# Decays and scan states in two shared PSUM homes instead of separate ones

**Profiler page.** One profiled execution on the slowest core, in us unless ns is written; L12 is line 12 of the kernel. 1 busy time (PEld: TensorE's weight loads), 2 busy tenths in 40 slices (PEclk: granted clock), 3 DMA queues, 4 the chain that ended last, 5 costly groups with the idle time before them and its releaser, 6 DMA issues.

```text
span 766.4 us, 13730 instructions
## 1 busy us (share of the span) xinstructions
PE 633.9 (83%) x4852; PEld 519.2 (68%) x4852; DVE 662.9 (86%) x1053; ACT 525.4 (69%) x1130; POOL 602.7 (79%) x479
## 2 busy tenths in 40 slices
PE   4798776498899898998899889989899888356888
PEld 3577564287678676886688667867687767245776
DVE  4873899799998999899989999899989997999931
ACT  5875755767796678776886779668867686456441
POOL 0171898699998989898989899798989889778721
PEclk8699998689999999999999999999999999679999
DMA  9501679777876798497859787779759685967100
GB/s 361 179 1 28 162 167 196 166 181 172 179 186 153 162 209 195 105 223 168 184 122 206 158 182 173 164 166 199 189 126 205 148 188 117 215 152 148 25 29 28
DMA packets 42437, 121.06 MB, mean 158 GB/s; under 512 B 5888, under 2 KB 14848, under 8 KB 42368
## 3 DMA queue, kind: packets, MB, share of 16 engines
q0 software_dynamic: 18864, 68.69, 47.2%
q1 hardware_dynamic: 23504, 51.49, 21.3%
HBM read 47.03 MB, written 4.46 MB: 67 GB/s over the span
## 4 chain that ended last, share of the span: by engine, by line
PE 30%; DVE 25%; POOL 18%; issue 15%; ACT 9%; DMA 2%; DVEq 0%; POOLq 0%; ACTq 0%
PE work L398 23%; DVE states L915 16%; POOL shared L1108 9%; PE stat L398 5%; DVE shared L926 4%; POOL hid_lo L1092 4%; POOL shared L1121 3%; ACT decay L728 2%; DVE hid L885 2%; PE decay L398 1%; ACT q L746 1%; DMA shared<-shared 1%; ACT dt L716 1%; DVE centred L873 1%; ACT L716 1%
## 5 line engine op out<-in xcount | busy, mean ns | idle before, releaser
L398 PE MATMUL work<-x_hi,q 128*128 128x256 f16 x1408 | 322.1, 278 | 46.7 <-DVE hid L885 21.1
L1108 POOL TENSOR_TENSOR shared<-u,b_row 128x1024 f32<-128x1024 f32 x127 | 342.3, 2706 | 0.5
L398 PE MATMUL work<-x_lo,q 128*128 128x256 f16 x1408 | 321.5, 278 | 0.0
L915 DVE TENSOR_TENSOR_SCAN states<-decay,last_state,shared 128x256 f32<-128x256 f32 x448 | 304.7, 739 | 3.7 <-issue 1.0
L728 ACT ACTIVATE decay<-dt,a_neg 128x256 f32<-128x256 f32 x512 | 220.6, 467 | 79.7 <-DVE states L915 77.8
L1092 POOL TENSOR_TENSOR hid_lo<-hid,hid_hi 128x256 f16<-128x256 f32 x176 | 143.3, 1071 | 67.7 <-ACT hid_hi L691 67.6
L398 PEld LDWEIGHTS work<-x_hi,q 128*128 128x128 f16 x1408 | 140.1, 100 | 80.5 <-DVE hid L885 31.1
L398 PE MATMUL work<-hid_hi,q 128*128 128x256 f16 x693 | 154.6, 274 | 17.3 <-POOL hid_lo L1092 14.4
L926 DVE TENSOR_TENSOR shared<-states,c_row 128x1024 f32<-128x1024 f32 x128 | 155.9, 1218 | 2.0
L398 PE MATMUL work<-hid_lo,q 128*128 128x256 f16 x693 | 154.5, 274 | 0.0
L398 PEld LDWEIGHTS work<-x_lo,q 128*128 128x128 f16 x1408 | 140.3, 100 | 19.9
(11 more groups left out here) (101 smaller groups left out, 549.1 us busy)
## 6 DMA issues: line engine op xcount, KB each, us to landing
shared<-shared POOLq DMA_DIRECT2D x131, 512.0 KB, 6.0
b_row<-bc_dram SPq DMA_DIRECT2D x32, 512.0 KB, 5.0
c_row<-bc_dram SPq DMA_DIRECT2D x32, 512.0 KB, 5.3
x_in<-xT SPq DMA_DIRECT2D x8, 512.0 KB, 5.3
outT<-shared SPq DMA_DIRECT2D x7, 512.0 KB, 3.2
shared<-w1T SPq DMA_DIRECT2D x4, 704.0 KB, 6.7
shared<-w2T SPq DMA_DIRECT2D x4, 704.0 KB, 11.7
shared<-w3T SPq DMA_DIRECT2D x3, 768.0 KB, 13.4
```

What stands on the lines that cost most here:

```text
L398: return nc.tensor.matmul(out, lhsT, rhs, start=start, stop=stop)
L915: nc.vector.tensor_tensor_scan(out=states[:, k, :], data0=decay[pair][:, k % 2, :], data1=dbx[:, g % DBX_RING, k, :], initial=state, op0=A ...
L1108: nc.gpsimd.tensor_tensor(dbx[:, g % DBX_RING, :, :], u[:, par, :, :], bcast(b_row[:, group % 2, n % ROWS, :]), ALU.mult).then_inc(dbx_don ...
```

**Old kernel.**

- time, median of 3: 767.13 us
- time of the profiled execution: 768.23 us
- its span: 766.4 us
- VectorE busy: 662.9 us (86%)
- TensorE busy (matmul): 633.9 us (83%)
- GpSimd busy: 602.7 us (79%)
- ScalarE busy: 525.4 us (69%)
- busy from 355 to 450 us (95 us): VectorE 90.87, TensorE 85.68, GpSimd 84.84, ScalarE 71.47 us
- scans with an initial state from SBUF (L915): 448, 304.7 us busy, 3.7 us idle before them, mean 739 ns
- product with C (L926): 128, mean 1218 ns
- copy of the last column (L931): 112, median 152 ns
- decays (L728): 512, mean 467 ns; ScalarE idle before them for 79.7 us, 77.8 of it until a scan was done
- chain that ended last: TensorE 30%, VectorE 25%, GpSimd 18%, issue 15%, ScalarE 9%

**Computes.**

```python
dt = jax.nn.softplus(jnp.einsum('blr,dr->bld', dt_raw, W_dt) + b_dt)
a = -jnp.exp(A_log)
d_a = jnp.exp(dt[..., None] * a[None, None])                    # decays
dbx = dt[..., None] * b_ssm[:, :, None, :] * x[..., None]

def step(h, inp):
    da_t, dbx_t, c_t = inp
    h = da_t * h + dbx_t                                        # states
    y = jnp.einsum('bdn,bn->bd', h, c_t)
    return (h, y)
# scanned over 2048 tokens, for 16 states of each of 512 channels; then
return y + x * D_param
```

**Modification.** The two PSUM tiles for decays (two k-tiles each) and the tile for states (four k-tiles) become two tiles of four k-tiles, used in turn by the states g. ScalarE writes the decays of state g into tile g % 2, and each scan writes its result over the decays that it reads. ScalarE now waits, once per state, for the copy (in the last chunk the product) of state g - 2. VectorE's wait ahead of a state's first scan is now for the copy that wrote that state's initial value in the chunk before. The copy of the last column stays on VectorE. The uses of the old tiles outside the scan move to parts of the new ones.

```diff
-        decay = [pb(f"decay{i}", [P, 2, TC]) for i in range(2)]
-        states = pb("states", [P, KD, TC])
+        scanned = [pb(f"scanned{i}", [P, KD, TC]) for i in range(2)]
...
+        first_z = [scanned[0][:, 0:2, :], scanned[0][:, 2:4, :]]
...
-                if not (isinstance(g, int) and g == 0):
-                    act.wait_ge(scan_done, KD * (g - 1) + 2 * pair + 2)
+                if g >= 2 and pair == 0:
+                    act.wait_ge(state_saved if g - 2 < NS * (NC - 1) else prod_done, g - 1)
                 for j in range(2):
                     k = 2 * pair + j
-                    ins = nc.scalar.activation(decay[pair][:, j, :], dt[:, par, k, :], ACT.Exp,
+                    ins = nc.scalar.activation(scanned[g % 2][:, k, :], dt[:, par, k, :], ACT.Exp,
                                                scale=a_neg[:, k, n:n + 1])
...
-                if pair == 0 and last(c) and n > 0:
-                    dve.wait_ge(prod_done, g)
-                elif pair == 0 and g > 0:
-                    dve.wait_ge(state_saved, g)
                 dve.wait_ge(decay_done, 2 * g + pair + 1)
+                if pair == 0 and not first(c):
+                    dve.wait_ge(state_saved, g - NS + 1)
                 dve.wait_ge(first_dbx if g == 0 and pair == 0 else dbx_done, g + 1)
                 for k in range(2 * pair, 2 * pair + 2):
                     state = 0.0 if first(c) else last_state[:, n, k:k + 1]
-                    nc.vector.tensor_tensor_scan(out=states[:, k, :], data0=decay[pair][:, k % 2, :],
+                    nc.vector.tensor_tensor_scan(out=scanned[g % 2][:, k, :], data0=scanned[g % 2][:, k, :],
                                                  data1=dbx[:, g % DBX_RING, k, :], initial=state,
                                                  op0=ALU.mult, op1=ALU.add).then_inc(scan_done, 1)
...
-                nc.vector.tensor_tensor(prod_of(c, n), states[:, :, :], bcast(c_row[:, group % 2, n % ROWS, :]),
+                nc.vector.tensor_tensor(prod_of(c, n), scanned[g % 2][:, :, :], bcast(c_row[:, group % 2, n % ROWS, :]),
                                         ALU.mult).then_inc(prod_done, 1)
...
-                dve.wait_ge(scan_done, KD * (NS * c + n + 1))
-                nc.vector.tensor_copy(last_state[:, n, :], states[:, :, TC - 1]).then_inc(state_saved, 1)
+                g = NS * c + n
+                dve.wait_ge(scan_done, KD * (g + 1))
+                nc.vector.tensor_copy(last_state[:, n, :], scanned[g % 2][:, :, TC - 1]).then_inc(state_saved, 1)
```

More of the change, by code:

```diff
@@ L155, in macaron @@
         bc_dram = nc.dram_tensor("bc_dram", (2, BC, TC), F32, kind="Internal").ap()
-        decay = [pb(f"decay{i}", [P, 2, TC]) for i in range(2)]
-        states = pb("states", [P, KD, TC])
+        scanned = [pb(f"scanned{i}", [P, KD, TC]) for i in range(2)]
         work = [pb(f"work{i}", [P, 2, TC]) for i in range(3)]
         stat = pb("stat", [P, 2, TC])
-        gamma_bank = decay[0]
+        first_z = [scanned[0][:, 0:2, :], scanned[0][:, 2:4, :]]
+        gamma_bank = first_z[0]
         first_spread = square[1][:, 0, :]
-        LAST_BANKS = [work[2], work[0], work[1], decay[0]]
+        LAST_BANKS = [work[2], work[0], work[1], first_z[0]]
         w_loaded = [[sem(f"w{m}_{q}_loaded") for q in range(KD)] for m in range(3)]
@@ L285, in half_bank @@
         def half_bank(i, j):
-            return work[j] if i == 1 else decay[j]
+            return work[j] if i == 1 else first_z[j]
         def token_half(j):
@@ L525, in _ @@
                 ffn_down(0, 0, m)
-            ln_var_of(0, 2, decay[0])
+            ln_var_of(0, 2, first_z[0])
             ffn_down(0, 0, 2)
@@ L537, in _ @@
                 pe.wait_ge(half_centred, j + 1)
-                first_projection(states[0:BC, 0, :], wbc, j, bc_mm)
+                first_projection(scanned[1][0:BC, 0, :], wbc, j, bc_mm)
                 half_var_of(1, 0, j)
@@ L541, in _ @@
             first_projection(stat[:, 0, :], wx, 1, dt_raw_mm)
-            project_dt(0, 0, decay[0])
-            project_dt(0, 1, decay[1])
+            project_dt(0, 0, first_z[0])
+            project_dt(0, 1, first_z[1])
             pe.wait_ge(half_out, 2)
@@ L614, in _ @@
                 for k in range(KD):
-                    ins = mm((states if j else stat)[:, 0, token_half(j)], mean_w[:, :], xln[:, k, token_half(j)], k == 0, k == KD - 1)
+                    ins = mm((scanned[1] if j else stat)[:, 0, token_half(j)], mean_w[:, :], xln[:, k, token_half(j)], k == 0, k == KD - 1)
                 ins.then_inc(half_mean, 1)
@@ L781, in _ @@
             ln_square_of(0, 2)
-            ln_spread_of(0, 2, decay[0])
+            ln_spread_of(0, 2, first_z[0])
             ln_hi_of(0, 2, 0)
@@ L792, in _ @@
                 for m in range(2 * pair, 2 * pair + 2):
-                    nc.scalar.activation(dt[:, 0, m, :], decay[pair][:, m % 2, :], ACT.Softplus,
+                    nc.scalar.activation(dt[:, 0, m, :], first_z[pair][:, m % 2, :], ACT.Softplus,
                                          bias=bdt[:, m:m + 1]).then_inc(z_read, 1)
@@ L896, in half_centre @@
                 nc.vector.tensor_tensor(centred[i][:, :, token_half(j)], src[:, :, token_half(j)],
-                                        (states if i == 2 and j else stat)[:, 0, token_half(j)].unsqueeze(1).to_broadcast([P, KD, P]),
+                                        (scanned[1] if i == 2 and j else stat)[:, 0, token_half(j)].unsqueeze(1).to_broadcast([P, KD, P]),
                                         ALU.subtract).then_inc(half_centred, 1)
@@ L996, in _ @@
             residual(0, 0, 0, x2(0), x_in[:, 0, :, :])
-            normalise(0, 2, centred[0], decay[0])
+            normalise(0, 2, centred[0], first_z[0])
             residual(0, 0, 1, x2(0), x_in[:, 0, :, :])
@@ L1003, in _ @@
             dve.wait_ge(half_spread, 2)
-            nc.vector.tensor_tensor(bc_out[:, :], states[0:BC, 0, :], first_spread[0:BC, :], ALU.mult).then_inc(bc_read, 1)
+            nc.vector.tensor_tensor(bc_out[:, :], scanned[1][0:BC, 0, :], first_spread[0:BC, :], ALU.mult).then_inc(bc_read, 1)
             for j in range(2):
```

**Forecast.** The prediction took VectorE to bound the scan stages; 51 places at 0.12 us give 6.1 us, of which 4.6 us were taken to be left after longer waits for TensorE, arriving at 762.5 us, range 757.5 to 768.0.

**Effect.** About level: a run takes 0.47% less time than it did.

The changed kernel takes 764.87 us (median of 6, 762.98 to 765.43), the kernel before on the same chips 768.23 us (median of 6), 3.4 us more. The ratio is 0.9953, 95% interval 0.9937 to 0.9970; put on 768.23 us, the interval is a gain of 2.3 to 4.8 us.

What follows compares the result with a forecast made beforehand.

Steps and rivals of the forecast that it cites:

- wait of VectorE for itself: At 51 places where a state's first scan directly follows a copy or product, removing it gives 0.12 us each, 6.1 us.
- ScalarE's head start: In the scan stages, ScalarE writing decays a state ahead: off the path, only shortening VectorE waits of 4.1 and 3.5 us.
- VectorE bounds the scan stages: In the middle scan stages, 355 to 450 us, VectorE is busy 90.9 of 95 us, ScalarE about 72.
- Part is lost again: VectorE comes earlier to residuals that wait for TensorE (9.2 us in six chunks), leaving 4.6 of 6.1 us.
- The way to the other side: Scans in the same PSUM places might take 20 ns more, 10.2 us over 512 scans, giving 772.7 us; slower: chance 0.13.

**Why the prediction was right.**

The change made the kernel faster by 3.4 us (ratio 0.9953, 0.9937 to 0.9970), and the main cause is a wait of VectorE for itself that two homes for the states made needless. With this wait put back alone, and the rest of the change kept, the kernel took 768.35 us, 0.9999 of the time before; with ScalarE's head start taken away alone it kept the whole gain (764.98 us, 0.9953). In the two kernels that differ in this wait alone and were timed side by side, both without the head start, it is worth 4.2 us (769.22 and 764.98 us). The prediction, 762.5 us in a range of 757.5 to 768.0, named this cause. It took 4.6 us off 767.13 us, the median of three runs; the median of six is 768.23, so 1.1 of the 2.4 us by which its number is too low lies in the starting point, and the rest in a gain of 3.4 us instead of 4.6. The range also held the 767.13 us that it started from, so that the time fell into it proves little by itself.

- **VectorE bounds the scan stages.** It held: the stages from first to last product take 638.9 to 639.4 us in the three traces with the wait everywhere, and 635.6 and 634.7 us in the two without it, a mean of 639.2 against 635.1.
- **ScalarE's head start is not on the path.** It held for the time: ScalarE's idle time before the decays fell from 79.7 to 31.5 us, turned into other waits of ScalarE, and brought nothing measurable in the whole. It wasn't quite nothing in a middle chunk: between the kernels that differ in it alone the chunk is shorter by 0.1 us (82.2 to 82.1) and by 0.3 us (82.7 to 82.4). A tanh that VectorE waits for comes earlier (0.54 us of waiting become 0.25, and 0.53 become 0.21), but the residual's wait for TensorE grows (1.88 us to 2.16, and 1.85 to 2.04). The last chunk is longer with the head start in both pairs of traces (76.7 us against 75.8, and 77.3 against 76.5); with one trace of each kernel that isn't shown to be more than chance.
- **The wait for itself costs 0.12 us at each of 51 places, where a scan directly follows a copy of the last column or a product, 6.1 us.** It held nearly to the digit: the count of 51 is that of both traces, before and after, and the distances shrank by 5.97 us in sum. A scan directly behind a copy starts 0.07 us behind the copy's start instead of 0.19, and one behind a product 1.15 us instead of 1.26.
- **Part is lost again, 1.5 us of 6.1.** This is the term that came out too small, if one did. By the medians 2.6 us were lost (5.97 less 3.4); the interval of the ratio allows 1.2 to 3.7, so 1.5 lies inside it. From first to last product the means leave 1.9 us (5.97 less 4.1), and after the last product the wait for GpSimd's last sum grew by another 0.5 us (0.72 to 1.18). The prediction named one place of loss, the residual that waits for TensorE because VectorE comes earlier. In the middle chunks that was mostly the wrong place. There the residual's wait grew from 1.85 to 2.15 us, but with VectorE's own wait gone and the decays still held back it is 1.9 us; the rest of its growth comes with ScalarE's head start, by a way that no run shows. What grows with VectorE's own wait gone is the wait for a mean (0.27 to 0.39 us a chunk, 0.40 without the head start) and the wait for the inverse deviation (0.82 to 0.94, 0.95 without it). In the last chunk a residual waits 2.28 and 2.27 us in the two kernels without the wait, where it waited 0.73 to 0.74 in the three with it everywhere; but it waits only 0.94 us in the kernel with the wait in the first chunk alone, so that loss isn't fixed. Without the head start the loss is 1.7 us (5.96 us of distances less 4.2 us of time), close to the forecast of 1.5.
- **The way to the other side, a slower scan in place.** A scan that writes over its input was to cost perhaps 20 ns more. It didn't come: the scan takes 739 ns in place as it did between two tiles, and with both old waits put back the kernel with the new layout takes 1.0008 (0.9988 to 1.0027) of the time before.

The Trainium skill, page "VectorE: DVE Perf Modes", section "The DRAIN you can't avoid", says that the next operation doesn't start until the pipe has emptied, that one which isn't held starts earlier, and that a semaphore after each of eight copies costs nothing extra. The overlap of neighbours without a wait, some 0.08 us here, agrees with the second. The third doesn't carry over to a wait: scans, copies and products raise their semaphores in all kernels here, and what costs time is the wait for the end of the operation just before. Neighbours with it don't overlap, and the whole kernel is faster by 3.4 us without 51 such waits. The measurement decides.

What stays open: what the places of the first chunk are worth, since that chunk took 69.7 to 71.5 us from trace to trace whatever the edit; with the wait put back at 8 places there the time was 765.15 us, 0.9963 of before (0.9945 to 0.9981), which fits 0.9 us lost as well as nothing lost. Where the gain was given back was read from the waits of single traces and not tested by a run of its own.

**What to carry to other kernels.**

On an engine that bounds a stage, look for waits on its own last instruction: compare the start-to-start distance of two neighbours with and without the wait, count the places where nothing stands between, and multiply. A second home for the data that forces such a wait is worth that product less what the next waits for other engines take back, here between 1.7 and 2.6 of 6 us; a long idle time that it frees on another engine may be worth nearly nothing. To tell two effects of one edit apart, put each old wait back alone, and then both: the pair of kernels that differ in one wait also shows which later waits that one lengthens.

**What the runs showed of the hardware.**

A scan whose output lies over its first operand in PSUM takes as long as one with output and operand in two tiles (739 ns against 739 ns for 256 elements; 739 to 742 ns over the five kernels that scan in place). On VectorE a wait for its own instruction before costs 0.11 to 0.12 us of start-to-start distance, be that instruction a copy of 4 elements per partition (0.15 us long; 0.19 us with the wait, 0.07 without) or a product of 1024 (1.22 us long; 1.26 and 1.15 us).
